# A packed last tile of the down product, 128-column turned maxima, and a new order of the parts

**Profile.** One profiled execution on the slowest core, in us unless ns is written; L12 is line 12 of the kernel. 1 busy time (PEld: TensorE's weight loads), 2 busy tenths in 40 slices (PEclk: granted clock), 3 DMA queues, 4 the chain that ended last, 5 costly groups with the idle time before them and its releaser, 6 DMA issues. The chain is left out here.

```text
span 2038.2 us, 50187 instructions
## 1 busy us (share of the span) xinstructions
PE 1930.9 (95%) x18360; PEld 1682.5 (83%) x18360; DVE 1817.0 (89%) x3118; ACT 1240.5 (61%) x2772; POOL 1273.5 (62%) x1740
## 2 busy tenths in 40 slices
PE   1579999999999999999999999999999999999996
PEld 1457888888888888888888888888888888888875
DVE  6248999999999999999999999999999999999986
ACT  1356666666666666666666666666666666666541
POOL 2236766766676667667666766676676667666541
PEclk9689999999999999999999999999999999999997
DMA  2566556655655565566556545655564565456300
GB/s 86 111 132 124 112 111 121 123 115 111 127 119 111 118 126 118 111 121 123 113 113 123 123 110 117 127 115 113 121 123 115 112 126 121 108 118 117 64 22 21
DMA packets 206468, 226.31 MB, mean 111 GB/s; under 512 B 27280, under 2 KB 193680, under 8 KB 193936
## 3 DMA queue, kind: packets, MB, share of 16 engines
q1 hardware_dynamic: 199696, 221.53, 52.3%
q10 hardware_dynamic: 6528, 1.57, 0.4%
HBM read 154.34 MB, written 67.11 MB: 109 GB/s over the span
## 5 line engine op out<-in xcount | busy, mean ns | idle before, releaser
L874 PE MATMUL ring<-wguT,xqT 128*128 128x512 f32 (+1 forms) x2304 | 553.1, 384 | 2.3 <-DVE xqT L694 2.3
L874 PEld LDWEIGHTS ring<-wguT,xqT 128*128 128x128 f32 x2304 | 410.4, 189 | 65.5 <-DVE xqT L694 3.1
L874 PE MATMUL ring<-wdT,hqT 128*128 128x256 f32 (+1 forms) x2304 | 331.6, 293 | 6.8 <-DVE hqT L694 6.8
L584 ACT ACTIVATE pr<-st_bank 128x512 f32<-128x512 f32 x512 | 309.8, 605 | 36.2 <-PE st_bank L937 33.6
L750 DVE TENSOR_REDUCE mneg<-s_bank 128x8 f32<-128x1024 f32 x256 | 306.6, 1198 | 27.2 <-PE s_bank L967 27.0
L874 PEld LDWEIGHTS ring<-wdT,hqT 128*128 128x128 f32 (+1 forms) x2304 | 291.9, 190 | 25.4 <-DVE hqT L694 7.3
L462 POOL TENSOR_TENSOR h<-u,yh 128x192 f32<-128x192 f32 x128 | 85.7, 669 | 226.2 <-DVE u L734 226.0
L937 PE MATMUL st_bank<-qs,ks 99*128 99x128 bf16 x2048 | 202.3, 221 | 15.6 <-DMA qs<-mT 7.7
L458 POOL TENSOR_TENSOR h<-u,yh 128x512 f32<-128x512 f32 x128 | 193.4, 1511 | 27.2 <-DVE u L729 18.2
L937 PEld LDWEIGHTS st_bank<-qs,ks 99*128 99x128 bf16 x2048 | 142.3, 98 | 53.7 <-issue 23.4
L466 POOL TENSOR_SCALAR qx_s<-qx_amax 128x32 f32<-128x32 f32 x64 | 101.8, 1591 | 123.8 <-DVE qx_amax L671 123.8
(11 more groups left out here) (126 smaller groups left out, 4519.4 us busy)
## 6 DMA issues: line engine op xcount, KB each, us to landing
ks<-k_scr SPq DMA_DIRECT2D x384, 128.0 KB, 7.3
q_scr<-qparts SPq DMA_DIRECT2D x384, 64.0 KB
k_scr<-kparts SPq DMA_DIRECT2D x384, 64.0 KB
qs<-q_scr SPq DMA_DIRECT2D x64, 384.0 KB, 4.8
x_in<-in_x_dram SPq DMA_DIRECT2D x64, 256.0 KB, 2.9
c_in<-in_ctx_dram SPq DMA_DIRECT2D x64, 256.0 KB, 8.6
qs<-q_scr SPq DMA_DIRECT2D x64, 256.0 KB, 5.5
x<-in_x_dram SPq DMA_DIRECT2D x64, 256.0 KB, 2.7
```

The source lines that it names most:

```text
L584: nc.scalar.activation(pr[:, n % PR_BUFS], st_bank[:].rearrange("p (h t) -> p h t", h=4), ACT.Exp).then_inc(p_ready, 1)
L874: ins = pe.matmul(dst, lhs[a][k], rhs[b][k], start=(k == 0 and i == 0), stop=(k == n - 1 and i == 2))
```

**Starting point.**

- time, median of 3: 2038.68 us (2038.46 to 2040.78)
- profiled execution: 2040.05 us, its span 2038.2 us, granted clock 0.981
- TensorE matmul busy: 1930.9 us, 95% of the span, 18360 instructions
- TensorE weight load busy: 1682.5 us, 83%
- VectorE busy: 1817.0 us, 89%, 3118 instructions
- ScalarE busy: 1240.5 us, 61%
- GpSimd busy: 1273.5 us, 62%

**Reference program.**

```python
x = x + tanh(g_xattn) * attention(layernorm(x), ctx, ctx)   # 128 sequences of 128 tokens, 256 wide, 16 heads of 16
x = x + tanh(g_ffn) * ffn(layernorm(x))

# attention: Q, K, V = projections with biases; softmax(Q K^T / 4) V; output projection with bias
# ffn, H = 256, I = 704:
gate = fp4_linear(x, w_gate)          # fp4_linear: both operands quantised in blocks of 16
y    = fp4_linear(x, w_up)
h    = silu(gate) * y
out  = fp4_linear(h, w_down)
```

**Patch.** The sixth tile of the down product is laid out on 128 rows: in `wdT[0]` rows 0 to 63 hold the high half of the weights and rows 64 to 127 the low half; in `hqT[0]` both halves of the rows hold the high half of the activations (one more ScalarE copy per group); in `hqT[1]` rows 64 to 127 are zero, written once in the setup. Two matmuls on 128 rows then stand for the three on 64 rows, and they come first in the product. `mparts` has 8 slots of 16 columns in place of 3, the last five zero, so that its transpose has a 128 by 128 weight tile; of its output 48 rows are read, as before. The lists of parts on all five engines are in a new order, some parts are one stage later or earlier, and the order of the ring's uses goes with it.

```diff
-        mparts = sb("mparts", [P, BATCHES, MAX_ROWS, HEADS], BF16)
+        mparts = sb("mparts", [P, BATCHES, P // HEADS, HEADS], BF16)
...
             for k0 in range(0, KF, 2):
                 for k, n, rows_ in hidden_tiles(k0 // 2):
-                    b = ring[:, len(tiles) % 4, :].rearrange("p (k t) -> p k t", k=2)
-                    tiles.append((lambda part, k=k, n=n: wdT[part][:, k:k + n, :], b[:, 0:n, :], rows_,
-                                  [(b[0:rows_, kk, t * P:(t + 1) * P], down_in[:, t * F + (k + kk) * P:t * F + (k + kk) * P + rows_])
+                    b = ring[:, len(tiles) % 4, :].rearrange("p (k t) -> p k t", k=2)[0:rows_, 0:n]
+                    hi = wdT[0][0:rows_, k:k + n, :]
+                    lo = wdT[1][:, k:k + n, :] if rows_ == P else wdT[0][LAST:P, k:k + n, :]
+                    tiles.append(([(hi, b)], [(lo, hi, b)],
+                                  [(b[:, kk, t * P:(t + 1) * P], down_in[:, t * F + (k + kk) * P:t * F + (k + kk) * P + rows_])
...
+            nc.gpsimd.memset(mparts[:], 0.0).then_inc(ident0, 1)
...
+            nc.scalar.activation(hqT[1][LAST:P, KF - 1, :], ident[LAST:P, 0:1].broadcast_to([LAST, TOK]), ACT.Identity, scale=0.0)\
+                .then_inc(w_zero, 1)
...
                 for k, n, rows_ in hidden_tiles(c):
                     nc.scalar.activation(hqT[0][0:rows_, k:k + n, :], hidden_psum(c, k, n)[0:rows_], ACT.Identity).then_inc(hqT_hi, 1)
+                if c == 2:
+                    nc.scalar.activation(hqT[0][LAST:P, KF - 1, :], hidden_psum(c, KF - 1, 1)[0:LAST, 0], ACT.Identity).then_inc(hqT_hi, 1)
...
-                lhs = [[t[0:(P if k < KF - 1 else LAST), k, b * SEQ:(b + 1) * SEQ] for k in range(KF)] for t in hqT]
-                rhs = [[t[0:(P if k < KF - 1 else LAST), k, :] for k in range(KF)] for t in wdT]
-                product(bank(DN)[:, b * D:(b + 1) * D], lhs, rhs).then_inc(down_ps, 1)
+                dst = bank(DN)[:, b * D:(b + 1) * D]
+                for part in range(2):
+                    pe.matmul(dst, hqT[part][:, KF - 1, b * SEQ:(b + 1) * SEQ], wdT[0][:, KF - 1, :], start=(part == 0), stop=False)
+                lhs = [[t[:, k, b * SEQ:(b + 1) * SEQ] for k in range(KF - 1)] for t in hqT]
+                rhs = [[t[:, k, :] for k in range(KF - 1)] for t in wdT]
+                product(dst, lhs, rhs, False).then_inc(down_ps, 1)
...
-                pe.transpose(pv_bank[0:MAX_ROWS * HEADS, 0:SEQ // 2].bitcast(BF16), mparts[:, b].rearrange("p t h -> p (t h)"),
+                pe.transpose(pv_bank[:, 0:SEQ // 2].bitcast(BF16), mparts[:, b].rearrange("p t h -> p (t h)"),
                              identb[:]).then_inc(mT_ps, 1)
```

More of the change, by code:

```diff
@@ L220, in group @@
             return g if 0 <= g < GROUPS else None
-        RING = [(5, attn_ready, 2, 1),
+        RING = [(2, qf_ready, 4, 4),
+                (8, hqT_lo, 4, 1),
                 (8, hqT_lo, 4, 2),
@@ L234, in flamingo_block @@
                 (6, gu_read, 4, 2),
+                (1, cT_lo, 1, 1),
                 (6, gu_read, 4, 3),
+                (1, xnT_lo, 1, 1),
                 (6, gu_act, 8, 6),
-                (1, cT_lo, 1, 1),
-                (8, o_ready, 1, 1),
-                (1, xnT_lo, 1, 1),
                 (6, gu_read, 4, 4),
-                (7, hqT_lo, 4, 1),
-                (1, qf_ready, 4, 4)]
-        OT0, HT1, KP, OT1, XQT, VP, AT, HT2, GU0, GU1, OP, GU2, GU3, GU4, CT, DN, XNT, GU5, HT0, QP = range(20)
+                (4, attn_ready, 2, 1),
+                (8, o_ready, 1, 1)]
+        QP, HT0, HT1, KP, OT1, XQT, VP, AT, HT2, GU0, GU1, OP, GU2, CT, GU3, XNT, GU4, GU5, OT0, DN = range(20)
         GU_USE = [GU0, GU1, GU2, GU3, GU4, GU5]
@@ L273, in weight_tiles @@
                 b = ring[:, i, :].rearrange("p (k t) -> p k t", k=KD)
-                tiles.append((lambda part, w=w: w[part][:], b, P,
+                tiles.append(([(w[0][:], b)], [(w[1][:], w[0][:], b)],
                               [(b[:, k, t * P:(t + 1) * P], src[:, t, k * P:(k + 1) * P]) for k in range(KD) for t in range(KD)],
@@ L280, in weight_tiles @@
                     b = ring[:, len(tiles) % 4, :]
-                    tiles.append((lambda part, k=k, col=col, w=w: wguT[part][:, k, col:col + w], b[:, 0:w], P,
+                    hi, lo = (wguT[part][:, k, col:col + w] for part in range(2))
+                    tiles.append(([(hi, b[:, 0:w])], [(lo, hi, b[:, 0:w])],
                                   [(b[:, t * P:(t + 1) * P], gu[:, col // P + t, k * P:(k + 1) * P]) for t in range(w // P)],
@@ L378, in _ @@
             for it in range(ITERS):
+                if (g := group(it, 2)) is not None:
+                    send_k(g, 0)
+                if (g := group(it, 0)) is not None:
+                    load_x(g)
+                if (g := group(it, 2)) is not None:
+                    send_q(g, 1)
                 if (g := group(it, 9)) is not None:
                     store(g)
+                if (g := group(it, 2)) is not None:
+                    send_k(g, 1)
                 if (g := group(it, 5)) is not None:
@@ L400, in _ @@
                     load_c(g)
+                if (g := group(it, 1)) is not None:
+                    send_q(g, 0)
             for r in range(X1_BUFS):
@@ L473, in _ @@
             for it in range(ITERS):
+                if (g := group(it, 4)) is not None:
+                    split_max(g, 0)
+                if (g := group(it, 6)) is not None:
+                    block_scale(qx, xq_steps, g)
                 if (g := group(it, 7)) is not None:
@@ L477, in _ @@
                     product_C(g, 1)
-                if (g := group(it, 4)) is not None:
-                    split_max(g, 1)
                 if (g := group(it, 7)) is not None:
                     block_scale(qh, hq_steps, g)
+                if (g := group(it, 1)) is not None:
+                    scale_and_shift(g, ln1, ln1_scale, mv, var_e, neg, rstd, shift, xn_ready)
                 if (g := group(it, 2)) is not None:
@@ L485, in _ @@
                     split_1(kf, kparts, k_split, g, kf_ready)
-                if (g := group(it, 2)) is not None:
-                    split_2(qf, qparts, q_split, g)
+                if (g := group(it, 4)) is not None:
+                    split_max(g, 1)
                 if (g := group(it, 5)) is not None:
@@ L490, in _ @@
                 if (g := group(it, 2)) is not None:
-                    split_2(kf, kparts, k_split, g)
+                    split_2(qf, qparts, q_split, g)
                 if (g := group(it, 6)) is not None:
                     product_A(g, 0)
-                if (g := group(it, 1)) is not None:
-                    scale_and_shift(g, ln1, ln1_scale, mv, var_e, neg, rstd, shift, xn_ready)
+                if (g := group(it, 2)) is not None:
+                    split_2(kf, kparts, k_split, g)
                 if (g := group(it, 5)) is not None:
                     scale_and_shift(g, ln2, ln2_scale, mv2, var_e2, neg2, rstd2, shift2, xn2_ready)
[L498 to L501, removed]
                 if (g := group(it, 6)) is not None:
@@ L615, in _ @@
                 if (g := group(it, 4)) is not None:
-                    exponential(g, 1)
+                    exponential(g, 0)
                 if (g := group(it, 2)) is not None:
                     second_part(qf, qparts, q_split, g)
+                if (g := group(it, 2)) is not None:
+                    take_v(g)
                 if (g := group(it, 5)) is not None:
                     high(aT[0][:], AT, aT_ps, g + 1, proj_ps, g, aT_hi)
+                if (g := group(it, 4)) is not None:
+                    exponential(g, 1)
+                if (g := group(it, 8)) is not None:
+                    hidden_high(g, 2)
                 if (g := group(it, 2)) is not None:
                     second_part(kf, kparts, k_split, g)
[L623 to L626, removed]
+                if (g := group(it, 6)) is not None:
+                    gate_A(g, 0)
+                if (g := group(it, 1)) is not None:
+                    normalise(xn, x_in[:, g % 2], ln1_scale, rstd, shift, g, xnT_ps, xn_ready)
+                if (g := group(it, 6)) is not None:
+                    up_A(g, 0)
                 if (g := group(it, 4)) is not None:
                     take_mT(g, 1)
-                if (g := group(it, 6)) is not None:
-                    gate_A(g, 0)
                 if (g := group(it, 4)) is not None:
                     exponential(g, 2)
-                if (g := group(it, 6)) is not None:
-                    up_A(g, 0)
                 if (g := group(it, 6)) is not None:
@@ L638, in _ @@
                     exponential(g, 3)
-                if (g := group(it, 5)) is not None:
-                    normalise(xn2, x1[:, g % X1_BUFS], ln2_scale, rstd2, shift2, g, xqT_ps, xn2_ready)
                 if (g := group(it, 1)) is not None:
-                    normalise(xn, x_in[:, g % 2], ln1_scale, rstd, shift, g, xnT_ps, xn_ready)
```

(165 more changed lines are left out.)

62 lines of the change are left out of this document (6 added, 56 removed).

**After the run.** The edit cost 4.2% of the run time.

The changed kernel took 2127.19 us (median of 4; 2121.21 to 2127.39), the kernel before 2038.57 us beside it: ratio 1.0425, 95% interval 1.0406 to 1.0445. It is slower by 89 us.

A forecast was written before the change was run, and what follows sets the result against it. TensorE's instruction stream was taken to set the 29.5 us period; 54 us from down products and about 19 from the maxima, less a quarter lost on VectorE, left 58 us: 1979 us predicted, range 1948 to 2018.

The forecast's parts named there:

- That TensorE's instructions set the period: Steady stretch: TensorE has work in all of every 400 us, so its instruction stream sets the 29.5 us group period.
- The saving on TensorE: Down product and turned maxima on TensorE: together the period falls by 1.1 to 1.2 us, to 28.3.
- 0.42 us less per down product: Down product of one sequence: 17 full matmuls take 2.08 us, not 2.50; 0.84 us less per group, 54 in all.
- the maxima: Score matmuls by the turned maxima: 128 columns remove a 0.12 us price twice per group; 0.2 to 0.4 us, about 19.
- That VectorE would be the danger: VectorE, busy 27.6 us per group: only about 0.7 us remains for all its waits at a 28.3 us period.
- three dependent quantisation steps in a row: VectorE's new order puts these steps side by side, exposing latencies; a quarter of the gain expected lost there.
- a quarter of the gain: Loss expected on VectorE from exposed latencies, leaving 64 times 0.9, 58 us.
- Its way to the other side: TensorE waits 1.6 us per group for VectorE or a ring bank: 102 us against 73, 2068 us; slower 0.08.

**Why the prediction was wrong.**

**The main cause.** The kernel became slower by 89 us because the new order of SyncE's list puts the load of x for the residual behind the second part of the keys, which ScalarE finishes late in the period. Before, this load stood directly behind the store of the result and ahead of all parts of the keys. With the store first in the list, exchanging only these two entries took the kernel from 2122.58 to 1986.79 us. The late load closes a circle: load, bias addition on GpSimd, residual, 17 us of VectorE's list without a wait, result, key product, second part of the keys, load. Its length is the period: 30.82 us in the one read, 31.24 on average, against 29.50 before, where TensorE alone set it. Where the load of x took 1 us longer to land, the period was 1 us longer in most groups.

**That TensorE's instructions set the period: right for before, wrong for after.** In the changed kernel TensorE was busy for 370 of 400 us in the steady stretch, and no engine was full. The period was that of a chain through four engines and a DMA, which no share of busy time shows.

**The saving on TensorE: right.** The prediction read 0.42 us less per down product and 0.2 to 0.4 us per group for the maxima, 73 us together at full use, and a period of 28.3 us. With these instructions alone in the old order the period was 28.36 us and the kernel took 1969.86 us, 69 us less than before. The terms were off in opposite directions: a down product takes 2.09 us where no score matmuls follow it, as forecast, but 2.32 where they do, so the two saved 0.59 us per group and not 0.84. The maxima and the instructions around them made up for it: they are what is left of the 1.14 us by which the period fell, 0.55 us, against 0.2 to 0.4. Where four score matmuls took 0.32 us ahead of the transpose of the maxima they take 0.22, the transpose 0.06 in place of 0.17.

The Trainium skill, in "TensorE: Matmul & The Clock Gate", section on LDWEIGHTS, says that a weight load goes by its columns and not by its rows. The trace agrees for the load itself: 186 ns with 64 rows, 190 ns with 128. It does not show in that number what the 64-row matmuls cost in the stream, 0.22 us each against 0.1225. For the columns the trace does not bear the sentence out: the weight load of the maxima took 99 ns with 48 columns and 97 ns with 128, and there the measurement decides. So the shorter stream around the maxima doesn't show in the load's own time either, and why the matmuls there came closer together stays open.

**That VectorE would be the danger: not what made the kernel slow.** The prediction took 0.7 us per group as the room for all of VectorE's waits and three dependent quantisation steps in a row as what would use it up, at a quarter of the gain. In the old order with the new instructions VectorE was busy for 1167.18 of 1200 us and TensorE still had work in 1197.80. In the new order those three steps cost little: the gaps between them are some tenths of a microsecond in all. With store and load moved forward in SyncE's list and VectorE's list untouched the kernel took 1981.31 us, 57 us less than before, where the prediction had 58 (its 1979 us is 2 us below its own sum, 2038.68 less 58). That this comes so near is in part luck: TensorE's only wait left there is for `result`, a part of VectorE's list, and no run shows what share the quantisation steps have in it.

**The step that failed.** The prediction treated the new order as a matter of VectorE's list and gave it a quarter of the gain. It put the new order of SyncE's DMA list at nothing, without a reason; those two entries alone were worth 136 us. The kernel before had the numbers: the second part of the keys went out at 1010.11 to 1011.29, a load of x takes 2.7 us to land, the bias addition 2.7 us (1.3 at its shortest), which is 1015.3 at the earliest, and the residual started at 1013.87. In that order a load behind that part had no room, and with the load put there the old order took 2342.53 us. Its way to the other side, TensorE waiting 1.6 us a group for VectorE or for a bank, named the symptom (1.42 us for the result, 0.74 for a row maximum) and not the cause, and gave it a price of 102 us and a chance of 8%.

**What the order was worth without the late load.** With store and load forward the new order took 1981.31 us, 11 more than the old order with the same instructions. The new order brought nothing here even when repaired. Its period was 28.81 us against 28.36 in the steady part, of which a shorter filling and emptying gave back a part, and TensorE's wait for the result, 0.55 us per period, was all the idle time that TensorE had left in 1400 us; no run took it away by itself.

**What one could still get wrong after the result.** The two visible waits look like two causes. Moving the result forward by 2.9 us of VectorE's work removed TensorE's wait for it and only 28 us of the time, because, as its trace reads, a second way through the quantised x led back to the same late load.

**What to carry to other kernels.**

When engine lists are put in a new order, follow each DMA in the issuing engine's list as well: an entry whose data come late holds back every independent entry behind it. For each load, add from the trace the release of the entry ahead, the landing and the work up to its consumer, and compare with where the consumer starts. The Trainium skill, "DMA: Bandwidth & Descriptors", rules for kernel authors, advises issuing a DMA early and waiting for it late; here "early" depended on the entry ahead and not on the load's own wait, and one place was worth 136 us. If every engine has idle time and the period is still longer, look for a circle over the iterations, and cut it at the link that all its ways share. A period that varies from one iteration to the next with the landing time of one DMA is a sign that this DMA is a link of the circle.

**What the runs showed that I had not expected.**

The same late load cost far more in the old order than in the new one: 2342.53 us against 2038.57, 304 us, where it cost the new order 146 (2127.19 against 1981.31). Its wait spread through GpSimd's list to ScalarE and from there to TensorE, which stood idle for 2.8 us. Behind that stand the granted clock was 0.50 in a stretch of 3 us, and 0.94 over 400 to 1600 us, so part of the loss there was TensorE's clock. In the changed kernel, with waits of 1.42 and 0.74 us, the clock was 1.00 over 400 to 800 us. How the 304 us divide between the waits and the clock was not measured.
